# Low-pass bands built from tap scalars, first loads in stages, the square of w1 on ScalarE, and the last output stored by column tile

**Trace summary.** How to read it: one execution, slowest core, us unless ns; L and a number is a source line. 1 busy time by engine, 2 the same in 40 slices (tenths; PEclk the granted TensorE clock), 3 DMA queues, 4 the chain that set the end, 5 groups by cost and what they waited for, 6 DMA issues and landing times.

```text
span 276.2 us, 4312 instructions
## 1 busy us (share of the span) xinstructions
PE 251.5 (91%) x1551; PEld 225.5 (82%) x1551; DVE 218.2 (79%) x351; ACT 208.2 (75%) x305; POOL 46.8 (17%) x72
## 2 busy tenths in 40 slices
PE   7696979986999999999999999999999997999880
PEld 7464557975979997999799979998899996988670
DVE  7449695738988896889688978897889978999931
ACT  1143747596899879997999889988997986887540
POOL 7135140302004200330033003300240003000000
PEclk9899999999999999999999999999999999999998
DMA  6969082900035003800290029002000100000023
GB/s 174 276 211 309 3 244 36 276 0 0 2 112 166 1 11 102 225 2 1 66 267 3 2 60 265 12 0 61 0 1 2 53 7 2 0 0 2 0 79 97
DMA packets 21017, 21.63 MB, mean 78 GB/s; under 512 B 921, under 2 KB 20739, under 8 KB 20996
## 3 DMA queue, kind: packets, MB, share of 16 engines
q1 hardware_dynamic: 20761, 21.14, 27.7%
q10 hardware_dynamic: 235, 0.21, 0.3%
HBM read 18.10 MB, written 3.24 MB: 77 GB/s over the span
## 4 chain that ended last, share of the span: by engine, by line
PE 70%; DVE 12%; ACT 6%; issue 4%; DMA 3%; POOL 2%; SPq 1%; POOLq 0%; DVEq 0%
PE psH L1116 20%; PE psB L1201 13%; PE psB L1116 7%; PE psC L1116 5%; PE psA L1184 4%; PE psA L1137 4%; PE psC L1170 4%; DMA seg<-in_L_attn_W_qkv 3%; PE psA L1216 2%; PE psC L1146 2%; DVE stats L846 2%; PE psB L1146 2%; DVE g L914 1%; PE psC L1177 1%; PE psH L1084 1%
## 5 line engine op out<-in xcount | busy, mean ns | idle before, releaser
L1116 PE MATMUL psH<-x_h,w_h 128*128 128x400 f32 x128 | 46.3, 362 | 1.6 <-ACT kq L495 1.3
L1201 PE MATMUL psB<-gl_h,w_h 128*128 128x400 f32 x128 | 45.6, 356 | 0.1
L1116 PE MATMUL psH<-x_h,w_l 128*128 128x400 f32 x128 | 44.1, 345 | 0.0
L1201 PE MATMUL psB<-gl_h,w_l 128*128 128x400 f32 x128 | 44.0, 344 | 0.0
L1116 PE MATMUL psH<-x_l,w_h 128*128 128x400 f32 x128 | 43.9, 343 | 0.0
L352 POOL TENSOR_TENSOR vareps<-moments,eps 128x4 f32<-128x4 f32 x14 | 15.7, 1124 | 162.2 <-DVE moments L852 162.2
L495 ACT ACTIVATE kq<-psH,b_q 128x400 int32<-128x400 f32 x64 | 37.6, 594 | 6.1 <-PE psH L1116 5.4
L1116 PEld LDWEIGHTS psH<-x_h,w_h 128*128 128x128 f32 x128 | 24.0, 188 | 7.3 <-issue 4.2
L914 DVE TENSOR_TENSOR g<-g 128x1600 f32<-128x1600 f32 x16 | 28.9, 1808 | 1.2 <-ACT g L510 1.2
L921 DVE SCALAR_TENSOR_TENSOR g<-kq,g 128x1600 f32<-128x1600 int32 x16 | 29.2, 1824 | 0.5
L503 ACT ACTIVATE g<-seg 128x1600 f32<-128x1600 int32 x16 | 24.7, 1544 | 6.3 <-DVE seg L902 6.2
(11 more groups left out here) (147 smaller groups left out, 537.5 us busy)
## 6 DMA issues: line engine op xcount, KB each, us to landing
xs<-in_x SPq DMA_DIRECT2D x14, 512.0 KB, 5.9
xs<-in_x SPq DMA_DIRECT2D x7, 448.0 KB, 4.2
xs<-in_x SPq DMA_DIRECT2D x7, 384.0 KB, 7.4
out<-h SPq DMA_DIRECT2D x23, 100.0 KB
g<-in_L_ffn_w SPq DMA_DIRECT2D x2, 1024.0 KB, 10.1
xs<-in_x SPq DMA_DIRECT2D x4, 256.0 KB, 5.5
seg<-in_L_attn_W_qkv SPq DMA_DIRECT2D x1, 768.0 KB, 8.3
out<-h SPq DMA_DIRECT2D x7, 96.0 KB
```

Source lines behind the costliest of these rows:

```text
L1116: last = nc.tensor.matmul(dst, lhs(a, c), rhs(b, c), start=(n == 0), stop=(n == len(terms) - 1))
L1201: nc.tensor.matmul(dst, w[:, c, d * P:(d + 1) * P], gl_h[:, c, :], start=(c == 0 and w is w2_h), stop=False)
```

**Timings so far.**

| what | value |
|---|---|
| time, median of 3 runs | 279.69 us (277.53 to 280.27) |
| the profiled execution: its time, its span | 278.13 us, 276.2 us |
| PE busy | 251.5 us (91%) |
| DVE busy | 218.2 us (79%) |
| ACT busy | 208.2 us (75%) |
| POOL busy | 46.8 us (17%) |
| PE busy in the first 10 us, in 10 to 20 us, in 20 to 30 us | 6.36, 8.72, 7.45 us |
| PE busy in 45 to 80 us | 31.64 of 35 us |
| PE busy in the last 16.2 us | 7.91 us |
| PE in the chain that ended last | 70% |

**Computes.**

```python
y = swapaxes(x, 1, 2)
for _ in range(2):
    y = _afb1d_low(y, h0)          # 8 taps, stride 2: 375 -> 191 -> 99 tokens
h = swapaxes(y, 1, 2)
h = h + attention(layernorm(h), W_qkv)      # one head, scale 256 ** -0.5
z = layernorm(h)
u = round256(z @ w1 + b1)                   # 256 -> 1024
u = round256(interp(u, 33 points of gelu on [-4, 4]))   # 0 below -4, u above 4
out = h + round256(u @ w2 + b2)             # 1024 -> 256
```

**Modification.** The bands are built in fewer elements: the first band by four `tensor_scalar` operations with tap scalars, four taps on each of two sets of 64 partitions, the second in a block of 8 by 32 columns, with its edges cut by two further operations; GpSimd makes iotas alone. The loads of the opening wait for each other, and W_qkv comes in two parts. The squares of w1 move from GpSimd to ScalarE. The bias preparation moves to the start of VectorE's order, and many items of the three orders change places, in the iteration as well. In the closing the last group's output is transposed, finished and stored by column tile of 128 features.

```diff
             sp.dma_start(taps[:, :], h0.partition_broadcast(P)).then_inc(h0_in, 16)
-            for i in range(2):
+            def load_half(i):
                 for j in range(BLOCKS):
+                    landed = x_lead[i] if j < BLOCKS // 2 else x_rest[i]
                     sp.dma_start(xs[0:x_rows[j], j, batches(i), :],
-                                 x_v[0, x_row[j]:x_row[j] + x_rows[j], batches(i), :]).then_inc(x_half[i], 16)
-                if i == 0:
-                    sp.dma_start(wqkv_raw, w_qkv.rearrange("(c p) d -> p c d", p=P)).then_inc(qkv_in, 16)
+                                 x_v[0, x_row[j]:x_row[j] + x_rows[j], batches(i), :]).then_inc(landed, 16)
+            load_half(0)
+            sp.wait_ge(x_lead[0], 16 * BLOCKS // 2)
+            sp.dma_start(wqkv_raw[:, 0:2 * DC, :], wqkv_v[:, 0:2 * DC, :]).then_inc(qkv_in, 16)
+            sp.wait_ge(x_rest[0], 16 * BLOCKS // 2)
+            load_half(1)
+            sp.wait_ge(qkv_in, 16)
+            sp.dma_start(wqkv_raw[:, 2 * DC:3 * DC, :], wqkv_v[:, 2 * DC:3 * DC, :]).then_inc(wv_in, 16)
+            sp.wait_ge(x_lead[1], 16 * BLOCKS // 2)
             sp.dma_start(w1_raw, w1.rearrange("(c p) f -> p c f", p=P)).then_inc(w1_in, 16)
...
 # GpSimd, opening
                 half_inverse_std(0, 0)
-                half_inverse_std(0, 1)
-                square_w1()
                 qk_high()
                 wv_high()
+                half_inverse_std(0, 1)
...
 # ScalarE
+            def square_w1():
+                act.wait_ge(w1_in, 16)
+                for c in range(DC):
+                    nc.scalar.activation(w1_sq[:, c, :], w1_raw[:, c, :], ACT.Square).then_inc(w1_squared, 1)
...
 # VectorE: the first band
+            for k in range(OWN):
+                last = nc.vector.tensor_scalar(first_placed[:, k, :], column_of, number_of[:, k:k + 1],
+                                               own_taps[:, k:k + 1], ALU.is_equal, ALU.mult)
...
 # VectorE, opening
+                biases()
                 half_moments(0, 0, y_first, y_half[0])
                 half_normalize(0, 0, y_first)
                 half_moments(0, 1, y_first, y_half[1])
+                qk_low()
                 half_normalize(0, 1, y_first)
-                biases()
+                wv_low()
                 half_tops(0)
...
 # VectorE, closing
+                finish(g5)
                 slopes(g7, 0)
+                segments(g7, 1)
                 rises(g7, 0)
-                segments(g7, 1)
+                rests(g7, 1)
                 lines(g7, 0)
-                rests(g7, 1)
                 slopes(g7, 1)
                 rises(g7, 1)
+                remainders(g7, 0)
                 lines(g7, 1)
-                finish(g5)
-                remainders(g7, 0)
                 remainders(g7, 1)
                 finish(g6)
-                finish(g7)
+                finish_columns(g7, 0)
+                finish_columns(g7, 1)
...
 # TensorE, opening
-                keep_busy(psC[:, 0, 0:COLS], 20)
+                keep_busy(psC[:, 0, 0:COLS], 13)
                 lowpass_matrix()
                 transposed_b1()
                 half_low_pass(0)
+                pe.wait_ge(lowpass_made, 1)
+                keep_busy(psC[:, 0, 0:COLS], 2)
                 product_qk()
+                half_low_pass(1)
+                half_transposes(0, 0, psB)
                 transposed_wv()
-                half_low_pass(1)
-                keep_busy(psB[:, 0, 0:COLS], 3)
-                half_transposes(0, 0, psB)
```

More of the change, by code:

```diff
@@ L25 @@
+import itertools
 from contextlib import ExitStack
@@ L95, in audio_layer @@
     band_at = [x_row[j] - in0[j] - first_input for j in band_of]
-    second_at = [max(at + x_rows[j] for at, j in zip(band_at, band_of)) + v * LANE for v in range(3)]
-    BAND = second_at[2] + LANE
+    REACH = max(at + x_rows[j] for at, j in zip(band_at, band_of))
+    SIDE, OWN = P // 2, TAPS // 2
     x_v = x.rearrange("(g b) n d -> g n b d", b=GROUP)
@@ L173, in audio_layer @@
         w1_sq = gl_l[:, :, :].rearrange("p c n -> p (c n)")[:, 0:DC * FF].rearrange("p (c n) -> p c n", c=DC)
-        offset, bands = (y[0:MID, 1, :, :].rearrange("p b d -> p (b d)")[:, v * BAND:(v + 1) * BAND]
-                         for v in range(2))
-        placed = raw(kq, TAPS, BAND)[0:MID, :, :]
+        scratch = y[:, 1, :, :].rearrange("p b d -> p (b d)")
+        place = itertools.accumulate((REACH, LANE, OWN, OWN, REACH, 3 * LANE), initial=0)
+        places = [scratch[:, lo:hi] for lo, hi in itertools.pairwise(place)]
+        column_of, lane_offset, number_of, own_taps, first_band, second_bands = places
+        first_placed = raw(kq, OWN, REACH)
+        second_placed = kq[:, 0, :, :].bitcast(F32).rearrange("p c n -> p (c n)")[
+            :, OWN * REACH:OWN * REACH + TAPS * LANE].rearrange("p (k l) -> p k l", k=TAPS)
         qk_f, wv_f = (kq[:, 1, :, :].bitcast(F32).rearrange("p c n -> p (c n)")[:, w * DC * D:(w + 1) * DC * D].rearrange(
@@ L271, in load, with store, store_columns @@
                                  x_v[f.n, x_row[j]:x_row[j] + x_rows[j], :, :]).then_inc(x_in, 16)
-            def store(e, blocks=range(BLOCKS)):
+            def store(e):
                 sp.wait_ge(fin_ready, e.n + 1)
-                for j in blocks:
+                for j in range(BLOCKS):
                     sp.dma_start(out_v[e.n, BLOCK * j:BLOCK * j + out_rows[j], :, :],
                                  h1[LANE * j:LANE * j + out_rows[j], e.ring, :, :]).then_inc(stored[e.ring], 16)
-            sp.dma_start(taps[:, :], h0.partition_broadcast(MID)).then_inc(h0_in, 16)
-            for i in range(2):
+            def store_columns(e, d, blocks):
+                sp.wait_ge(fin_ready, e.n + 1 + d)
+                for j in blocks:
+                    sp.dma_start(out_v[e.n, BLOCK * j:BLOCK * j + out_rows[j], :, d * P:(d + 1) * P],
+                                 h1[LANE * j:LANE * j + out_rows[j], e.ring, :, d * P:(d + 1) * P]
+                                 ).then_inc(stored[e.ring], 16)
+            sp.dma_start(taps[:, :], h0.partition_broadcast(P)).then_inc(h0_in, 16)
+            def load_half(i):
                 for j in range(BLOCKS):
+                    landed = x_lead[i] if j < BLOCKS // 2 else x_rest[i]
                     sp.dma_start(xs[0:x_rows[j], j, batches(i), :],
-                                 x_v[0, x_row[j]:x_row[j] + x_rows[j], batches(i), :]).then_inc(x_half[i], 16)
-                if i == 0:
-                    sp.dma_start(wqkv_raw, w_qkv.rearrange("(c p) d -> p c d", p=P)).then_inc(qkv_in, 16)
+                                 x_v[0, x_row[j]:x_row[j] + x_rows[j], batches(i), :]).then_inc(landed, 16)
+            wqkv_v = w_qkv.rearrange("(c p) d -> p c d", p=P)
+            load_half(0)
[6 more added lines that the diff above has]
+            sp.wait_ge(x_lead[1], 16 * BLOCKS // 2)
             sp.dma_start(w1_raw, w1.rearrange("(c p) f -> p c f", p=P)).then_inc(w1_in, 16)
@@ L299, in _ @@
                 iteration(Group(k), k + 3 < NG, True)
-            store(Group(NG - 1), range(BLOCKS // 2))
+            last = Group(NG - 1)
+            store_columns(last, 0, range(BLOCKS))
+            store_columns(last, 1, range(BLOCKS // 2))
             for ring in range(RING):
-                sp.wait_ge(stored[ring], 16 * BLOCKS * len(range(ring, NG, RING)))
+                sp.wait_ge(stored[ring], 16 * BLOCKS * (len(range(ring, NG, RING)) + (ring == last.ring)))
         @block.gpsimd
@@ L308, in _ @@
                            allow_small_or_imprecise_dtypes=True)
-            nc.gpsimd.iota(offset[:, 0:second_at[0]], [[1, second_at[0]]], base=first_input,
-                           channel_multiplier=-2, allow_small_or_imprecise_dtypes=True).then_inc(offsets_made, 1)
-            nc.gpsimd.iota(offset[:, second_at[0]:BAND], [[0, 3], [-2, LANE]], base=0, channel_multiplier=1,
-                           allow_small_or_imprecise_dtypes=True).then_inc(offsets_made, 1)
[L313 to L323, removed]
+            nc.gpsimd.iota(number_of[:, :], [[1, OWN]], base=0, channel_multiplier=2,
+                           allow_small_or_imprecise_dtypes=True)
+            nc.gpsimd.iota(lane_offset[:, :], [[-2, LANE]], base=0, channel_multiplier=1,
+                           allow_small_or_imprecise_dtypes=True)
+            nc.gpsimd.iota(column_of[:, :], [[1, REACH]], base=first_input, channel_multiplier=0,
+                           allow_small_or_imprecise_dtypes=True).then_inc(offsets_made, 1)
             nc.gpsimd.memset(ident[:, :], 0.0).then_inc(cleared, 1)
@@ L372, in wv_high @@
                 nc.gpsimd.tensor_copy(wv_h[:, :, :], wv_f).then_inc(qkv_high, 1)
[L374 to L378, removed]
             def opening():
@@ L600, in opening @@
                 half_softmax(1)
+                copy_y(g1, tokens_H)
+                half_p(1)
                 half_v(1)
-                half_p(1)
+                square_w1()
```

(128 more changed lines are left out.)

147 lines of the change are left out of this document (62 added, 85 removed).

**Outcome.** Run time went down by 3.4%.

The kernel after takes 269.78 us (median of 4 runs, 268.46 to 269.95) where the kernel before takes 279.25 us (median of 4, 277.53 to 280.27): a ratio of 0.9657, with a 95% interval of 0.9598 to 0.9716. That is faster by 9.5 us, or 7.9 to 11.2 us by the interval.

What follows compares the result with a forecast made beforehand. TensorE was taken to bound the middle, a chain through several engines the two ends. Opening gains of 7.6 us less 2.5 us left about 5, plus 1 at the end: 6 us, 279.7 to 273.7 us, range 268.5 to 278.5 us.

Steps and rivals of the forecast that it cites:

- 2 us for q and k landing earlier: Opening: with staged loads and two thirds of W_qkv asked for, it lands near 9 us instead of 11.46, gaining about 2 us.
- 3.1 us for the square of w1: Opening: moving GpSimd's square away returns the second half's normalisation from 3.87 us towards the first half's 0.73, gaining 3.1 us.
- 2.5 us for the bias work: Opening: bias work in the chain from 23.18 to 25.66 us falls into idle time at VectorE's front, gaining 2.5 us.
- 2.5 us taken off for what may follow: Opening: 2.5 us deducted for queue gaps between loads, ScalarE taking two squares, and group 1's loads possibly becoming the limit.
- Nothing from the iterations: Middle: TensorE is busy 39.94 of 40 us, so reordered iterations bring nothing and cost only where they open a stall.
- 1 us at the end: Closing: column tiles halve the last transposes and finish, group 6's transposes waited 1.70 us, eight smaller stores replace four; gain 1 us.
- stages of loads that each pay a full latency: Opening: x's half 1 and w1 land some 5 us later, TensorE idles, time 283 us; slower by over 1% given 0.05.

**Why the prediction was right, and where it was not.**

The main cause of the measured 9.5 us is the new order of work in the opening, on all four engines together. Put alone into the kernel before, with the square of w1 on ScalarE and the biases first, it gives 275.18 us beside 278.95 us (ratio 0.9778 to 0.9906), and group 1 starts 4.19 us earlier, of 4.64 us in the full change. That is the largest part, about half of the 8.2 us in the traces and 3.8 of 9.5 us between the medians. The rest lies in the reordered iterations (1.63 us in the traces), in the hand-over to the last group and the closing (0.54 us) and in the output by column (1.39 us in the traces, 1.5 us by taking it back). The medians differ by 1.3 us more than the traces, as the profiled execution of before, with 278.13 us, was shorter than its median. The parts measured alone (opening 3.8 us, iterations 1.4 us, output 1.5 us) come to 6.7 us; where the other 2.8 us between the medians arise was not measured. The smaller bands were not taken back alone. An estimate of their share comes from two traces with the new orders of the opening and the loads in one row: group 1 starts at 69.14 us with the new bands and at 70.01 us with the old ones, 0.9 us apart.

The prediction's direction and range held: 269.78 us lies between 268.5 and 278.5 us, 1.3 us from the lower end. Its likeliest 273.7 us was 3.9 us too high. Its terms for the opening were wrong in three places that nearly cancelled, which is luck, and it put the iterations at nothing.

- **2 us for q and k landing earlier.** Their weights did land at about 9.5 us, near the 9 us forecast, and it brought nothing. TensorE's granted clock was 0.53 of full from 8 to 15 us, the low of its two levels (1.2 GHz) for nearly all of it, after it had been busy for 4.01 of the first 7 us, where before it had been for 5.23. So the low pass ahead of the product took 1.93 instead of 1.06 us, two dummy products added 1.04 us, and the product started at 11.74 instead of 11.50 us. With all loads issued in one row again the kernel took 269.45 us, the same within the runs.
- **3.1 us for the square of w1, which held up a normalisation on VectorE.** The mechanism was right: the normalisation fell from 3.87 to 0.74 us. The Trainium skill, page "SBUF — State Buffer", section "SBUF: two separate sides", calls the port pair that GpSimd shares with VectorE (for VectorE's two-port modes, or two inputs in SBUF) an exclusive lock, held for a whole instruction. The trace agrees: before, each of the normalisation's two instructions took 1.98 us, beside the square's two of 1.90 and 1.94 us, and it ended at 23.17 us, 0.15 us behind the square's end at 23.02 us. The size was off further along the path, which the sum left out: the square moved alone gives 2.7 us at the maximum of the scores, 2.0 us at the input of the first up product, but 0.98 us at the first rounding of group 1. Of what was lost, 0.9 us went between that input and the first rounding of group 0, where TensorE's clock was at half from 38 to 41 us behind a wait of 1.87 us. Between the medians it gave 2.1 us (ratio 0.9909 to 0.9991).
- **2.5 us for the bias work, moved to the front of VectorE's order.** This step failed. It was added to the square's term although the two lie on one chain with another path beside it. With the normalisation early, the maximum waits for TensorE's scores, and the biases fit into that time: moved to the front on top of the square, they changed the start of group 1 by 0.03 us.
- **2.5 us taken off for what may follow.** This hedge made the opening's sum 5 us, close to the 4.64 us measured, but not for its reasons. One of them, that ScalarE takes on the squares, cost VectorE a wait of 0.41 us. The 3.2 us that the square and the biases don't explain came from orders that the prediction didn't price. About 0.9 us of them is the stretch at half clock in the trace of the square alone, which the trace with all orders of the opening doesn't have (full clock from 28 to 70 us). The rest is read at the low pass of group 2: it moved ahead of the first up chunk, from 45.14 to 38.31 us, into a stretch where before had dummy products; the softmax of group 1 had stood behind its copy, moments and normalisation (54.69 us on the chain that ended last). With it group 1's second norm came 5.2 us earlier, and TensorE's wait for it fell from 2.34 to 0.47 us. That these orders as a whole bring it was measured; that the low pass is the one that matters most is read from the traces, and it wasn't moved by itself.
- **Nothing from the iterations, since TensorE is busy for 39.94 of 40 us.** This step failed too. An iteration went from 28.76 to 28.56 us at the same full busy share. Read from the start of one set of products to the start of the next, the output's transposes took 0.79 instead of 1.07 us and the scores 1.70 instead of 1.85 us, while the up, down and value products took 0.2 us more in all; why these sets got shorter stays open. A busy share of 100% in a profile whose matmuls overlap isn't the least time. From group 1 to group 6 it was 144.43 and then 142.80 us, and half of this gain lies in the last passage, from group 5 to group 6 (29.34 and 28.55 us): there ScalarE had worked without a break from 212.54 us to group 6's first rounding at 218.63 us. Alone in the kernel before, the reordered iterations took 277.93 us beside 279.28 us.
- **1 us at the end.** It was 1.4 to 1.5 us from the output by column alone. The 1.70 us wait for the finish of group 5 did go, but it was replaced: TensorE now waits 2.7 us, in three pieces, for ScalarE's copies of the gelu output, and the stretch from group 7's first rounding to the last rounding of the output gained 0.11 us only.

What would have made it slower, stages of loads that each pay a full latency, didn't happen: the second half of group 0's input was multiplied at 15.00 us, before at 15.42 us.

**What to carry to other kernels.**

Costs that lie one behind the other on a chain can't be added up when another path runs beside them: take one away, find what the next instruction then waits for, and only then price the second. When an opening is bound by waits, look which work of later groups is ready early and can stand in front of the bound work instead of dummies; here that brought 3.2 us at the start of group 1 in the traces, where the one visible hold-up, taken away alone, brought 1.0 us (2.1 us between the medians). And a tile that is finished, stored and waited for in one piece at the very end is worth splitting, even at twice the number of stores.

**What the runs showed of the hardware that was not expected.**

TensorE's clock fell in the middle of a kernel after a short pause: with the iteration's orders alone it was granted 0.51 of full from 69.2 to 72.7 us after 0.85 us of work in 3.2 us, and the 24 products that form group 2's values took 4.18 us where the kernel before took 3.04 us. With the opening's orders alone it was 0.51 from 231 to 234.5 us, after 1.18 us of work in 3 us. With the square alone on ScalarE it was 0.50 from 38 to 41 us, after 0.13 us of work from 35 to 37 us. The kernel before had the same wait of 2.34 us before its transposes at 66.73 us as the kernel with the iteration's orders, and kept the full clock. So such a pause costs a fall in some executions and none in others. The Trainium skill, page "TensorE: Matmul & The Clock Gate", section "HAM oscillation — how this bites in real kernels", describes work after a wait that starts at the low clock; these three traces agree with it, that of before doesn't show it.

The spread of the runs goes with the clock. Of 25 runs of the kernel before, the two with a mean granted clock of 0.996 took 277.77 and 278.03 us, and the five at 0.976 to 0.978 took 280.24 to 281.06 us. The kernel after has shorter waits (0.47 us before those transposes), but that it gains by fewer such falls isn't shown: its four runs had mean clocks of 0.982 to 0.992, within the range of before.
